# Reordering the tail of a two-layer attention and feed-forward kernel, and splitting its last output

**Trace summary.** One profiled execution on the slowest core, in us unless ns is written; L12 is line 12 of the kernel. 1 busy time (PEld: TensorE's weight loads), 2 busy tenths in 40 slices (PEclk: granted clock), 3 DMA queues, 4 the chain that ended last, 5 costly groups with the idle time before them and its releaser, 6 DMA issues.

```text
span 372.7 us, 9057 instructions
## 1 busy us (share of the span) xinstructions
PE 351.1 (94%) x3038; PEld 233.0 (63%) x3038; DVE 294.1 (79%) x1172; ACT 308.8 (83%) x910; POOL 207.6 (56%) x222
## 2 busy tenths in 40 slices
PE   6987799998989999999999999999999999998976
PEld 6875466676766466746675667556655756475554
DVE  3767997997999779977997799869986998584343
ACT  3376579999979899988998999899998998799531
POOL 1665657667755556665766476647663776163000
PEclk9899899999999999999999999999999999999999
DMA  7900000000000000000000000000000000000001
GB/s 239 349 24 1 0 3 3 0 3 3 2 3 1 2 0 3 3 0 2 3 2 1 3 0 3 2 4 0 2 3 0 3 2 3 28 2 3 29 2 56
DMA packets 2547, 7.31 MB, mean 20 GB/s; under 512 B 413, under 2 KB 653, under 8 KB 2501
## 3 DMA queue, kind: packets, MB, share of 16 engines
q1 hardware_dynamic: 1701, 4.41, 3.5%
q10 hardware_dynamic: 720, 1.99, 1.6%
q0 software_dynamic: 80, 0.33, 0.3%
HBM read 5.68 MB, written 1.05 MB: 18 GB/s over the span
## 4 chain that ended last, share of the span: by engine, by line
PE 62%; DVE 20%; ACT 11%; issue 4%; DMA 2%; POOL 0%; SPq 0%; DVEq 0%; ACTq 0%; POOLq 0%
PE ps L409 17%; PE ps L644 7%; PE ps L671 6%; PE ps L703 6%; PE ps L696 5%; PE ps L584 5%; DVE pp L1169 4%; ACT pp L923 4%; PE ps L619 4%; PE ps L585 4%; DVE cs L1150 2%; DVE sn L1153 2%; DMA ct<-in_ctx_dram 2%; ACT sqr L842 1%; PE ps L636 1%
## 5 line engine op out<-in xcount | busy, mean ns | idle before, releaser
L409 PE MATMUL ps<-wqkv_raw,xs 128*128 128x512 f32 x192 | 101.7, 631 | 2.4 <-DVE sn L1153 2.4
L923 ACT ACTIVATE pp<-pp,nm 128x128 f32<-128x128 f32 x256 | 99.0, 394 | 0.0
L344 POOL TENSOR_TENSOR cs<-cs,sn 128x512 f32<-128x512 f32 x64 | 81.5, 1274 | 7.9 <-DVE sn L1153 7.3
L337 POOL TENSOR_TENSOR pp<-pp,pri 128x512 f32<-128x512 f32 x64 | 66.3, 1040 | 17.7 <-DVE pri L1176 17.0
L1169 DVE CUSTOM_DVE_ANT_0 pp<-ps,tb,rr 128x128 f32<-128x128 f32 x256 | 74.4, 347 | 0.5
L356 POOL TENSOR_SCALAR ssc<-ss 128x16 f32<-128x16 f32 x32 | 7.8, 244 | 90.4 <-DVE ss L1161 90.4
L1150 DVE TENSOR_TENSOR cs<-ps,ctab 128x512 f32<-128x512 f32 x64 | 43.9, 685 | 8.1 <-ACT sqr L842 7.8
L923 ACT ACTIVATION_READ_ACCUMULATOR pp<-pp,nm 128x1 f32 x256 | 49.5, 193 | 0.0
L409 PEld LDWEIGHTS ps<-wqkv_raw,xs 128*128 128x128 f32 x192 | 31.3, 191 | 27.6 <-issue 23.1
L671 PEld LDWEIGHTS ps<-rT 64*128 64x128 f32 x512 | 31.9, 191 | 23.7 <-issue 23.7
L1161 DVE TENSOR_REDUCE ss<-sqr 128x16 f32<-128x1024 f32 x32 | 38.5, 1203 | 9.6 <-ACT sqr L842 9.5
(11 more groups left out here) (140 smaller groups left out, 569.8 us busy)
## 6 DMA issues: line engine op xcount, KB each, us to landing
wqkv_raw<-in_wqkv_dram SPq DMA_DIRECT2D x2, 768.0 KB, 15.3
out_dram<-shared SPq DMA_DIRECT2D x4, 256.0 KB, 2.3
w_raw<-in_w_dram ACTq DMA_DIRECT2D x1, 682.0 KB, 8.8
xt<-in_x_dram SPq DMA_DIRECT2D x2, 256.0 KB, 6.7
wo_raw<-in_wo_dram ACTq DMA_DIRECT2D x1, 512.0 KB, 10.7
xt<-in_x_dram SPq DMA_DIRECT2D x1, 512.0 KB, 12.2
w_raw<-in_w_dram ACTq DMA_DIRECT2D x1, 384.0 KB, 14.1
ct<-in_ctx_dram SPq DMA_DIRECT2D x2, 180.0 KB, 7.8
```

The source lines that it names most:

```text
L337: T(pp[m.j][:, a, :, :], pp[m.j][:, a, :, :], pri[m.j][:, a * 4:a * 4 + 4].unsqueeze(2).to_broadcast([128, PAIRS, 128]), ALU.mult).then_in ...
L344: T(cs[m.j][:, part], cs[m.j][:, part], sn[m.j][:, part], ALU.add).then_inc((aq_done, ak_done)[s], 1)
L409: mm(ps[:, bank, :], xs[:, m.b, 0:N], wqkv_raw[:, m.layer, part * INNER:(part + 1) * INNER], start=True, stop=True).then_inc((q_ps, k_ps, ...
L923: A(pp[m.j][:, a, c, :], pp[m.j][:, a, c, :], ACT.Exp, bias=nm[m.j][:, a * 4 + c:a * 4 + c + 1], scale=-1.0, accum_out=psum_[m.j][:, a * 4 ...
```

**Timings so far.**

| what | before |
|---|---|
| median of 3 runs | 374.67 us (372.8 to 375.57) |
| the profiled execution: time, span | 374.47 us, 372.7 us |
| busy share of the span PE, DVE, ACT, POOL | 94%, 79%, 83%, 56% |
| PE busy in 352.0 to 357.0 us | 3.12 of 5.00 us |
| PE busy in 357.0 to 369.2 us | 12.17 of 12.20 us |
| the stores, median from issue to landing | 2.3 us, 256 KB each |

**Computes.**

```python
x = x + tanh(g_xattn) * cross_attention(layernorm(x), ctx_768)      # 120 context tokens of 96
y = layernorm(x)
for l in range(2):
    q, k, v = split(shift_token(y) @ wqkv[l])                       # 8 heads of 64
    o = local_attention(rotary_xpos(l2norm(q) * qs[l], l2norm(k) * ks[l]), v)   # window 64
    y = y + o @ wo[l]
    a, g = split(layernorm(shift_token(y)) @ w1[l] + b1[l])         # 2 * 341
    y = y + (a * gelu(g)) @ w2[l] + b2[l]
x = x + tanh(g_ffn) * y
```

**Change tried.** It has three parts. On TensorE, the value product of chunk 0 of group 6 moves from behind the transposes of the last attention weights to between the next-to-last attention and its output projection. On VectorE, the statistics of group 7 move ahead of the gates of chunks 0 and 1 of group 6, and the scaling of group 7 moves ahead of the biased residual (`unshifted`) of group 7. The last group's output goes to two banks, two sequences in each; the products back are issued half by half, and each half has its own result instruction and its own store.

```diff
@@ sync
-            for g in range(NG):
+            for g in range(NG - 1):
                 sp.wait_ge(ot_ready, g + 1)
                 sp.dma_start(out[:, g * GB:(g + 1) * GB, :], ot[g][:]).then_inc(stored, 16)
-            sp.wait_ge(stored, 16 * NG)
+            for a in (0, 2):
+                sp.wait_ge(ot_ready, NG + a // 2)
+                sp.dma_start(out[:, (NG - 1) * GB + a:(NG - 1) * GB + a + 2, :], ot[NG - 1][:, a:a + 2, :]).then_inc(stored, 16)
+            sp.wait_ge(stored, 16 * (NG + 1))
@@ tensor
+        def tail_bank(G, i):
+            return OB if G == TAIL or i >= 2 else FB
...
                 for i in range(GB):
-                    mm(ps[:, TF[G - TAIL], i * D:(i + 1) * D], stg[g][:, i, :], idn, start=(i == 0), stop=False)
+                    if G > TAIL and i == 2:
+                        pe.wait_ge(ot_ready, NG - 1)
+                    mm(ps[:, tail_bank(G, i), i * D:(i + 1) * D], stg[g][:, i, :], idn, start=(i == 0 or (G > TAIL and i == 2)), stop=False)
...
+            def last_back(c, half):
+
+                o, m = CH[c]
+                pe.wait_ge(u_ready[c], GROUPS)
+                for i in (2 * half, 2 * half + 1):
+                    last = mm(ps[:, tail_bank(GROUPS - 1, i), i * D:(i + 1) * D], uu[0:m, c, i * N:(i + 1) * N], w2_raw[0:m, DEPTH - 1, c, :],
+                              start=False, stop=(c == 2 and i % 2 == 1))
+                if c == 2:
+                    last.then_inc(f_last, 1)
...
                     attend(at(0))
+                    tail_value(G, 0)
                     out_proj(at(0))
                     weights_T(at(1))
-                    tail_value(G, 0)
                     tail_gate(G, 0)
...
                     tail_rows(G + 1)
-                    for c in range(3):
-                        tail_back(G + 1, c)
+                    last_back(0, 0)
+                    last_back(0, 1)
+                    last_back(1, 0)
+                    last_back(2, 0)
+                    last_back(1, 1)
+                    last_back(2, 1)
@@ vector
+            def last_result(half):
+
+                a = 2 * half
+                dve.wait_ge(f_last, half + 1)
+                V.scalar_tensor_tensor(out=ot[NG - 1][:, a:a + 2, :].rearrange("p b n -> p (b n)"),
+                                       in0=ps[:, tail_bank(GROUPS - 1, a), a * D:(a + 2) * D], scalar=tg[:, 1:2],
+                                       in1=xt[:, (NG - 1) * GB + a:(NG - 1) * GB + a + 2, :].rearrange("p b n -> p (b n)"),
+                                       op0=ALU.mult, op1=ALU.add).then_inc(ot_ready, 1)
...
             unshifted(G)
+            h_statistics(G + 1)
             gate(G, 0)
             gate(G, 1)
-            h_statistics(G + 1)
+            h_scaled(G + 1)
             unshifted(G + 1)
-            h_scaled(G + 1)
             gate(G, 2)
             gate(G + 1, 0)
             tail_result(G)
             gate(G + 1, 1)
             gate(G + 1, 2)
-            tail_result(G + 1)
+            last_result(0)
+            last_result(1)
```

More of the change, by code:

```diff
@@ L219, in build @@
         f_upd = sem("f_upd")
+        f_last = sem("f_last")
         st_T, st_ready, ot_ready = sem("st_T"), sem("st_ready"), sem("ot_ready")
@@ L635, in tail_back @@
                 for i in range(GB):
-                    last = mm(ps[:, TF[G - TAIL], i * D:(i + 1) * D], uu[0:m, c, i * N:(i + 1) * N], w2_raw[0:m, DEPTH - 1, c, :],
+                    last = mm(ps[:, tail_bank(G, i), i * D:(i + 1) * D], uu[0:m, c, i * N:(i + 1) * N], w2_raw[0:m, DEPTH - 1, c, :],
                               start=False, stop=(c == 2 and i == GB - 1))
                 last.then_inc(f_acc[c], 1)
+            def last_back(c, half):
[6 more added lines that the diff above has]
+                    last.then_inc(f_last, 1)
             def row_tiles(t, bank, done):
```

**Outcome.** Faster: a run takes 0.83% less time than it did.

The changed kernel takes 372.0 us (median of 12 executions, 369.86 to 373.17), the kernel before 374.88 us (12 executions, 372.8 to 376.1). The ratio taken over these runs is 0.9917, with a 95% interval of 0.9892 to 0.9943, and the medians differ by 2.88 us: about 3 us faster. The profiled execution took 371.68 us, with a span of 369.9 us.

The account below looks back on a forecast made before the run. TensorE was taken to set the end in the tail. Gains of 0.8 (value product), 1.4 (statistics) and 0.45 us (half result and store) sum to 2.65 us off 374.67, so 372.0 us; range 370.0 to 373.6.

Parts of the forecast that it names:

- Both gaps: TensorE's only two waits in the last 30 us: 1.0 us for the copied attention outputs, 1.9 us for the last reciprocal deviations.
- The value product in the gap: TensorE's tail: the moved product fits the 1.02 us wait for the copied outputs; the last attention begins 0.8 us sooner.
- The statistics before the two gates: VectorE's tail: statistics put first hand on the deviations 1.4 us sooner, leaving 0.5 of TensorE's 1.9 us wait.
- The gates had time: The two later gates run under ScalarE's logarithm, the transposed rows and the residual matmuls, before TensorE asks for them.
- The half result: Behind the last 24 products only half a result remains, some 0.4 us in place of 0.75: 0.35 us gained.
- The half store: At the kernel's end the last store carries only 128 KB: 0.1 us gained.
- the upper bound: A gain over 1% would need 3.75 us, more than both gaps and the result hold together; chance 0.10.
- The feared opposite: Two smaller stores complete about 2 us later if the second waits; with small gains lost, 375.0 us; slower by over 1%: 0.02.
- the clock of the early stretch: Rival: the first 60 us' clock makes the gain, TensorE makes up for late statistics, tail stays 27.6 us; no chance given.

**Why the prediction came out, and where its terms were off.**

The main cause, outright: in the last 30 us (the tail, from the start of the next-to-last attention to the end) TensorE's waits and the work behind its last product set the time, and the change shortened both. TensorE waited 1.0 us for the attention outputs and 1.9 us for the deviations before, and 0.7 us for the deviations and a new 0.2 us for the last copied attention weights after; the last result and its store took 0.77 us less. The waits fell by 2.0 us and the two pieces of the tail that hold them by 0.63 + 1.22 = 1.85 us; the difference was not followed. The tail became 30.24 - 27.63 = 2.61 us shorter. Each part undone alone brings its share back: 1.18 us for the statistics' place, 0.58 for the value product's place, 0.74 for the halves (0.47 of it the store), 2.50 in all. Most of the remaining 0.11 is rounding of the spans: counted to the end of the last result, where the chain has two decimals, the first two shares are 26.59 - 25.38 = 1.21 and 26.00 - 25.38 = 0.62 us.

The forecast was 372.0 us, a gain of 2.65 us (0.7%), and 372.0 was measured, a gain of 2.88 us by the medians. Both gaps were rightly named and the sum held, but its closeness is in part luck. Three of its terms were too large and one too small, and they cancelled; single executions of the changed kernel spread over 3.3 us; and the interval of the ratio reaches past a gain of 1%.

- **The value product in the gap, predicted 0.8 us, measured 0.63.** The mechanism was right: the product fits while ScalarE copies the attention outputs, and the projection starts 2.12 us after the attention instead of 2.11. The forecast let the last attention begin 0.02 us after the attention weights were copied; TensorE began 0.14 us after it (347.27 to 347.40). It also counted the start of before from the chain, 348.29, where the timeline has 348.22. These two, 0.12 and 0.07, make the missing 0.2.
- **The statistics before the two gates, predicted 1.4 us, measured 1.22.** With the old order alone put back, TensorE waited 1.9 us instead of 0.7 for the deviations and the tail was 1.18 us longer, so the place of the statistics is the cause. The forecast took the gates' 1.41 us off and left the statistics' length as it was. But they took longer: 353.57 - 352.15 = 1.42 us on the chain, where before it was 355.61 - 354.38 = 1.23. Before, their first instruction is recorded from 354.30 us, 0.08 before the last gate ends at 354.38, and the first aggregation is recorded ahead of the small separator on `mark_v`; after, all four came behind it. Why the records are in this order no run shows. The lines of the kernel before:

```profile
354.30 0.88 DVE L1189 BATCH_NORM_STATS2 hst<-ps 128x6 f32<-128x128 f32 x4
355.22 0.18 DVE L1192 BATCH_NORM_AGGREGATE hmv<-hst 128x2 f32<-128x6 f32 x1
355.24 0.06 DVE L261 MEMSET mark_v<- 128x1 f32 x1
```

- **The gates had time, as predicted.** From the deviation rows to the last result the tail takes 12.98 us before and 12.99 after: no product on TensorE waits for a gate that now runs later.
- **The half result, predicted 0.35 us, measured 0.27.** An instruction on half of the columns was taken to need 0.4 us; it took 0.48 with 256 columns where one with 512 took 0.75.
- **The half store, predicted 0.1 us, measured 0.5.** This is the term that was mis-sized most, and it stood on no row. A store of 256 KB landed 2.3 us after its issue, one of 128 KB 1.8 us after. It also bears on the upper bound: the forecast said that 3.75 us is more than both gaps and the result hold together, and left the store out, which gave 0.5 us more. With both halves of the result but a single store, the time from the last result to the end went back from 2.25 to 2.73 us. The feared opposite, a second store that waits for the first for some 2 us, did not happen: the first was issued at 366.79 us, and its bytes had moved before those of the second began. The GB/s that the DMA engines moved in the changed kernel, from 366 us on, 0.175 us a number:

```profile
GB/s 0 0 0 0 0 0 0 0 0 199 363 188 0 0 181 357 205 6 0 0 0 0 0 0 0 0 0 0 0 0 0 0 0 0 0 0 0 0 0 0
```

In windows of 0.02 us, the last store's transfer keeps the DMA engines busy from 370.82 to 371.64 us before (0.82 us) and from 368.50 to 369.04 us after (0.54 us). So 0.28 of the 0.5 us is shorter moving, which the trace of the kernel before could have told; where the other 0.2 lies was not followed. The Trainium skill, "DMA: Bandwidth & Descriptors", section "Anatomy of one DMA — SWDGE (gpsimd) path", gives for transfers issued by GpSimd (here SyncE issues them) a fixed part of about 2.0 us and a part that grows with the bytes at 436 GB/s; an estimate by that page is 0.30 us for 128 KB less. The trace agrees that most of the time stays, and the 0.28 us of shorter moving is near that estimate; but the 1.8 us at half the size lie below the fixed 2.0, and the part that went was 0.5 us in all, and the measurement decides.

Could the gain be the clock of the early stretch instead? Its granted clock does differ between executions, and in the profiled pair it was 0.91 of full speed over the first 60 us before and 0.94 after. But the tail, where the granted clock was 1.00 in both up to the last product, is 2.61 us shorter by itself, and executions with the same mean granted clock give the same answer: at 0.986 the kernel before took 375.47 us (median of 7) and the changed one 372.73 (6), at 0.995 373.04 (5) and 370.19 (4). That is 2.74 and 2.85 us, near the tail's 2.6.

**What to carry to other kernels.**

At the end of a software pipeline, list the waits of the engine that sets the end, and ask of each what stood in the queue of the engine that it waits for: here two gates whose results were not needed yet stood ahead of four short statistics that were, and a change of order alone gained 1.2 us. The same holds on the engine itself: work that is ready belongs into its wait, above all work that would otherwise delay something later; moving one product gained 0.6 us. And behind the last product, count the store: halving the last result and the last transfer paid 0.74 us, more of it from the store than from the result.

**What the runs showed that was not expected.**

**The early clock spreads the times by more than the whole change.** The kernel before took 372.66 to 376.62 us in 27 executions beside these experiments; those with a mean granted clock of 0.995 took 373.04 us (median of 5), and those of 0.980 to 0.982 took 376.0 to 376.6 (5 executions). In six profiled executions, of the kernel before, the changed one and four with a part undone, which differ only in the last 30 us, the granted clock from 60 to 340 us was 1.00, and over the first 60 us it goes with the start of the next-to-last attention: 0.97 with 341.09 and 341.10 us, 0.94 with 342.27, 0.91 with 342.46, 342.99 and 343.13. The stretches from 30 to 45 us show one place where it happens; first the kernel before, then the changed one (us, the stretch's length, busy times, then the granted clock as the third number from the end):

```profile
30.00:40.00 10.00, 5.97 (x29) 3.48 (x29) 7.29 (x22) 6.36 (x20) 6.66 (x8) 1.00 0.00 1
40.00:45.00 5.00, 4.99 (x27) 2.49 (x26) 4.96 (x16) 2.70 (x5) 3.79 (x5) 0.66 0.00 0
```

```profile
30.00:40.00 10.00, 5.97 (x29) 3.44 (x29) 7.29 (x22) 6.43 (x20) 6.66 (x8) 1.00 0.00 1
40.00:45.00 5.00, 4.43 (x32) 2.36 (x30) 4.96 (x16) 3.00 (x6) 3.79 (x5) 1.00 0.00 0
```

In both, TensorE was busy for 5.97 of the 10 us ahead; then one execution was granted 0.66 from 40 to 45 us, a mixture of the full 2.4 GHz and 1.2 GHz, and the other the full clock. The change does not touch this stretch, and why the clock fell in one execution alone no run shows. So with spreads of this size a part worth 0.6 us cannot be read from the medians: with the value product put back the median was 371.84 us, no slower than the changed kernel, while its trace shows the tail 0.58 us longer. At equal mean clocks its few executions were slower: by 0.3 us at 0.986 (one execution), by 0.4 at 0.991 and by 0.9 at 0.995 (two each).

**A table load came close to taking over.** In the changed kernel ScalarE's logarithm, which waits for the statistics, stands behind a load of its function table. The load ran from 352.05 us for 1.28, and so ended 0.27 us before the logarithm began:

```profile
352.05 1.28 ACT L1045 ACT_TABLE_LOAD   x1
353.60 0.30 ACT L969 ACTIVATE lnh<-hmv,epst 128x4 f32<-128x4 f32 x1 [0.27 <-DVE hmv L1215]
```

Before, that idle time was 1.48 us. By these times, statistics that came over 0.27 us sooner still would have met this load; no run tried it. The Trainium skill, "ScalarE: Activation LUTs", section "What ACT_TABLE_LOAD costs", states about 1,283 ns for the load itself, and the trace agrees with 1.28 us.
